# Patch embedding in float32 products, weight passes on ScalarE and gate exponentials on GpSimd, in an eight-core ViT layer

## Chip, cores and metric

The kernel runs on all 8 cores of one Trainium2 chip. Every core takes 16 of the 128 images and the cores exchange nothing. The metric is the device time in microseconds of the slowest core; for the kernel before it is the median of 3 runs.

## What is computed

```python
h = patches(x) @ W.T + b                      # 768 -> 256
h = h + attention(layernorm(h))               # local and global branch, 8 heads of 16 each
h = h + ffn(layernorm(h))                     # silu(gate) * up, down; 256 -> 1024 -> 256
...
combined = concat([local_out, repeat(global_out, 4)])
gate_w = softmax(combined @ w_gate + b_gate)  # over 2 values for each token
return concat([gate_w[..., 0:1] * local_out, gate_w[..., 1:2] * global_out])
...
scale = 1.0 / clip(mean(abs(w)), 1e-05)       # for each of the three FFN weights
wq = clip(round(w * scale), -1.0, 1.0) / scale
```

An image gives 196 tokens, so one core has 3,136 rows. Both attentions are causal; the global one works on groups of four tokens.

## The kernel before

The rows are cut into 25 tiles of 128 (the last has 64), t = 0 to 24. Attention works on 20 **slots**: the 16 images, and after the first image of each four a global slot for the four together. The FFN goes by tiles again.

The order of the work is written out by hand for each engine: behind the definitions of its steps stands a list of several hundred calls, and semaphores hold an engine where it would run ahead. DMAs are issued by SyncE alone, in the order of its list.

The steps that the change and the prediction speak of:

- **Embedding of a tile on TensorE.** Tiles 0 to 2 (`embed_direct`, L600): six float32 products of 256 columns with the weight. Each is recorded as two matmuls. Tiles 3 to 24: x and the weight are each held as a rounded high part and the rest, in the format float32r, and there are eighteen products recorded as one matmul each: `embed_high` multiplies `x_hi` by `w_hi` and `w_lo` (L617, L620), `embed_low` multiplies `x_lo` by `w_hi` (L628). The two may stand apart in TensorE's list.
- **The parts of x.** `x_high` (L1918) rounds a tile on ScalarE. `x_low` subtracts on VectorE for tiles 3 to 6 (L2519, a line shared by all its tensor_tensor steps) and on GpSimd for 7 to 24 (L3382). The weight's parts are `w_high` (L1910) and `w_low`. There are four buffers `xt`, and two each of `x_hi` and `x_lo`; a load of x waits until `x_low` of the tile that had its buffer is done.
- **Layernorm 1 of a tile.** `keep_h` and `stats1` on VectorE, `factors1` on GpSimd (L3293 to L3299, with a power for the inverse root, L3296), `normalise1` on ScalarE or GpSimd (L3316), `turn_ln1` on TensorE (L638).
- **q and k.** `project_qk` (L648), `high_part` on ScalarE, `rest_part` on VectorE, `low_part` on GpSimd (L3341, L3344), then six small DMAs for each (`spread_part`), behind which the scores (`score`, L712) wait.
- **FFN weights.** For j = 0 to 2 a 1 MB load, `sum_weight` (L2562), `weight_total` on TensorE (L589), `scale_weight`, and `clip_weight` in three steps on VectorE: scale and min, max into int16, cast to bfloat16.
- **Gate of a batch of three tiles.** `gate_logits` on VectorE, `gate_exp` on ScalarE (L2037), `gate_weights` on VectorE, `gated_add` on GpSimd (L3391, L3395). ScalarE also does the softmax's exponentials (L2006) and the FFN's silu (L2072), and a table load stands where it changes from one to the other.
- **`keep_warm`** (L607): four products of a constant, 20 times, 4 of them ahead of everything and 16 in the last part.

Of the kernel before, what the change touches and what calls it, by code (L numbers as in the profile page):

```python
# [6 lines left out]
F32R = mybir.dt.float32r  # L7
# [7 lines left out]
P = 128  # L15
# [66 lines left out]
XT = 4  # L82
XB = 2
RS = 3
ON_ACT = 7
DIRECT = 3
ON_DVE = 7
# [45 lines left out]
def free(engine, semaphore, value):  # L133
# [7 lines left out]
    w_hi_ready w_lo_ready raw_free raw_sum tot_ps scaled clipped wo_ps wo_ready bo_ready ocb ones_set one_rows_set zeroed  # L141
    ident filled consts key_ones
    xh_ps tok_ps ln1t_ps qk_ps v_ps comp_ps gqk_ps gv_ps s_ps sh_ps st_ps av_ps tb_ps at_ps o_ps z_ps up_ps dn_ps turned0 turned1
    x_hi_ready dn_read ln1_ready ln1t_ready hi_ready v_ready cg_ready ghi_ready gv_ready exp_ready ot_ready aot_ready
# [4 lines left out]
    x_lo_ready ve1_ready nm1_ready rstd1 nb1_ready mid_ready low_ready glow_ready mhi_ready mrest_ready mmid_ready mpart_ready  # L149
# [3 lines left out]
def build(nc, a, out):  # L153
    ctx = ExitStack()
    with ctx:
# [6 lines left out]

        w_hi = sb("w_hi", [P, KP, E], F32R)
        w_lo = sb("w_lo", [P, KP, E], F32R)
# [27 lines left out]
        still = sb("still", [P, 2], BF16)  # L192
        spare = sb("spare", [1, MOMENTS + 1], F32)
# [4 lines left out]
        x_hi = sb("x_hi", [P, XB, KP, P], F32R)  # L198
        x_lo = sb("x_lo", [P, XB, KP, P], F32R)

# [72 lines left out]
        w_tok = pt0[:, :, :, :].rearrange("p b h c -> p (b h c)")[:, 0:KP * E].rearrange("p (k e) -> p k e", k=KP)  # L273
# [36 lines left out]
        def _(sp):  # L310
# [101 lines left out]
            load_tok(2)  # L412
            load_first(0)
            load_tok(1)
            load_first(1)
            load_first(2)
            load_x(1)
            load_x(2)
            load_bias_tok()
            load_x(3)  # L420
            load_qkv()
            load_x(4)
            load_x(5)
            load_x(6)
            load_x(7)
            load_weight(0)
            load_x(8)
            load_proj()
            load_x(9)
            load_comp()  # L430
            load_x(10)
            load_x(11)
            load_weight(1)
# [3 lines left out]
            load_x(13)  # L437
            spread_part(0, True)
            spread_part(1, False)
            spread_global(0, 0, True)  # L440
# [3 lines left out]
            load_x(14)  # L444
            key_ones()
            spread_part(3, True)
            spread_part(2, True)
            place_shifts(0)
            place_shifts(1)
            load_weight(2)  # L450
            spread_part(2, False)
            spread_part(3, False)
            place_shifts(2)
            load_x(15)
            load_x(17)
            load_x(16)
            spread_part(4, False)
            spread_part(5, True)
            place_shifts(3)
# [3 lines left out]
            spread_global(1, 1, True)  # L463
            spread_global(1, 0, True)
            spread_global(1, 0, False)
            load_x(18)
            spread_global(1, 1, False)
            spread_part(6, True)
            spread_part(6, False)
            load_x(20)  # L470
            place_shifts(5)
            spread_part(7, True)
            turn_prod(0)
            load_x(19)
            place_shifts(6)
            spread_part(7, False)
            turn_prod(1)
            turn_prod(2)
            place_shifts(7)
            load_x(22)  # L480
            place_shifts(8)
            store(0)
            load_x(23)
            turn_prod(3)
            store(1)
            load_x(21)
            place_shifts(9)
            turn_prod(4)
            store(2)
            spread_part(8, True)  # L490
            load_x(24)
            turn_prod(5)
            store(4)
            spread_part(9, True)
            spread_part(9, False)
            spread_part(8, False)
            spread_global(2, 0, True)
# [3 lines left out]
            store(3)  # L501
            turn_prod(7)
            spread_global(2, 0, False)
            spread_part(10, True)
            spread_part(11, False)
            turn_prod(8)
            store(5)
            spread_part(10, False)
            spread_part(11, True)
            turn_prod(9)  # L510
            place_shifts(10)
            store(6)
            turn_prod(10)
            place_shifts(11)
            store(9)
            store(7)
            place_shifts(12)
            place_shifts(13)
            turn_prod(11)
# [14 lines left out]
            place_shifts(16)  # L534
            store(8)
            turn_prod(12)
            place_shifts(17)
            turn_prod(13)
            store(10)
            place_shifts(18)  # L540
            place_shifts(19)
            turn_prod(14)
            turn_prod(15)
            store(11)
            turn_prod(16)
            store(13)
            store(12)
# [3 lines left out]
            turn_prod(19)  # L551
            store(15)
            store(16)
            turn_prod(20)
            store(17)
            turn_prod(21)
            store(18)
            turn_prod(22)
            store(20)
            turn_prod(23)  # L560
            store(19)
            turn_prod(24)
            store(21)
            store(22)
            store(23)
# [7 lines left out]
        def _(pe):  # L573
# [17 lines left out]
            def embed_direct(t, b):  # L591
# [16 lines left out]

            def embed_high(t, b):

                pe.wait_ge(S["x_hi_ready"], t - DIRECT + 1)
                n = tile_rows(t)
                o = bank[b][0:n, 0:E]
                for k in range(KP):
# [216 lines left out]
            def up(t, half, b_gate, b_up):  # L831

                pe.wait_ge(S["zt_ready"], t + 1)
                if t == 0:
                    pe.wait_ge(S["clipped"], 4)
# [2867 lines left out]
```

## Time and profile before

| what | value |
|---|---|
| median of 3 runs (lowest, highest) | 339.39 us (339.34, 339.63) |
| the profiled execution's own time | 337.37 us |
| its span on the slowest core (core 6) | 335.7 us |
| spans of its eight cores | 328.0 to 335.7 us |
| TensorE, VectorE, ScalarE, GpSimd busy | 312.5, 270.4, 239.3, 228.4 us |
| embedding products recorded | 36 matmuls direct, 396 with halves |
| ScalarE's table loads | 22 |

A busy TensorE may still be one that works slowly, so the start of one step to the start of the next is the better price of it. Matmuls overlap, and the busy time of a group is no sum of its durations. What one core waits for differs from core to core where DMAs are concerned.

### The profile page before, as it was taken

The page shows a single profiled execution, that of the slowest core. Times are in us where ns is not written, and L with a number is a line of the kernel's source. Part 1 is how long each engine was busy: PE and PEld are TensorE (multiplying, and loading weights), DVE is VectorE, ACT ScalarE, POOL GpSimd, SP SyncE. Part 2 cuts the span into 40 slices and gives each one's busy share as a digit, 9 for nine tenths or more (in the row PEclk, how much of TensorE's full clock was granted, in tenths as well). Part 3 has the DMA queues.
Part 4 walks back from the last instruction along what each step waited for, and adds up shares of the span by engine and source line. Part 5 has one row for each costly group of instructions (what it writes and reads, how often), then busy time and mean ns, then how long its engine had stood idle before and what let it go on. Part 6 is the DMA issues. An engine that isn't in the chain of part 4 may idle for free. (4 is left out here: it accounts for less than half of the span.)

```text
span 335.7 us, 9279 instructions; the slowest of 8 cores (328.0 to 335.7 us)
## 1 busy us (share of the span) xinstructions
PE 312.5 (93%) x3150; PEld 236.3 (70%) x3150; DVE 270.4 (81%) x707; ACT 239.3 (71%) x492; POOL 228.4 (68%) x459
## 2 busy tenths in 40 slices
PE   7799988989998998999999999999998998899788
PEld 3698977768877676777786767788765875645344
DVE  0388697965698989897879999847999899989981
ACT  0447444265467897999889777684898889998862
POOL 6039999784887776678888676878837638458313
PEclk9999999995999999999999999999999999999999
DMA  6876996493444654146245485145336201324343
GB/s 175 211 216 187 318 201 138 94 231 110 88 81 114 133 118 75 38 112 98 63 122 96 116 149 97 53 88 78 68 76 126 51 2 34 78 67 90 86 110 87
DMA packets 57745, 37.55 MB, mean 112 GB/s; under 512 B 37106, under 2 KB 53858, under 8 KB 57314
## 3 DMA queue, kind: packets, MB, share of 16 engines
q1 hardware_dynamic: 57698, 36.95, 48.5%
q8 instruction: 26, 0.43, 0.6%
q14 instruction: 21, 0.17, 0.2%
HBM read 15.02 MB, written 3.21 MB: 54 GB/s over the span
## 5 line engine op out<-in xcount | busy, mean ns | idle before, releaser
L2649 DVE TENSOR_REDUCE nmax<-bank 68x2 f32<-68x392 f32 (+2 forms) x104 | 58.7, 589 | 3.9 <-PE bank L715 2.1
L2006 ACT ACTIVATE pt<-bank 128x392 f32<-128x392 f32 (+2 forms) x112 | 47.8, 471 | 18.9 <-PE bank L755 14.7
L840 PE MATMUL bank<-w_up,zt 128*128 128x512 bf16 (+1 forms) x200 | 49.7, 379 | 3.3 <-ACT zt L2061 2.4
L2072 ACT ACTIVATE sg<-bank,au 128x512 f32<-128x512 f32 (+1 forms) x50 | 33.5, 686 | 7.4 <-PE bank L840 4.5
L2519 DVE TENSOR_TENSOR prod<-bank,sg 128x512 f32<-128x512 f32 (+1 forms) x50 | 33.1, 679 | 2.9 <-ACT sg L2072 2.5
L617 PE MATMUL bank<-w_hi,x_hi 128*128 128x256 f32 (+1 forms) x132 | 34.4, 297 | 1.0 <-ACT x_hi L1918 1.0
L840 PEld LDWEIGHTS bank<-w_up,zt 128*128 128x128 bf16 (+1 forms) x200 | 17.5, 98 | 22.0 <-issue 5.0
L3382 POOL TENSOR_TENSOR x_lo<-xt,x_hi 128x768 fp32r<-128x768 f32 (+1 forms) x18 | 32.5, 1805 | 0.1
L3366 POOL TENSOR_SCALAR_AFFINE_SELECT pt<-pt 128x1024 f32<-128x1024 f32 (+1 forms) x32 | 28.7, 909 | 5.3 <-ACT pt L2006 5.1
L620 PE MATMUL bank<-w_lo,x_hi 128*128 128x256 f32 (+1 forms) x132 | 32.1, 281 | 0.0
L3408 POOL TENSOR_TENSOR res<-res,h 128x256 f32<-128x256 f32 (+1 forms) x25 | 18.3, 736 | 19.9 <-ACT res L2091 19.9
L2082 ACT ACTIVATE p<-prod,pq 128x1024 int16<-128x1024 f32 (+1 forms) x25 | 28.7, 1149 | 3.5 <-DVE pq L2785 3.3
L1918 ACT CAST x_hi<-xt 128x768 fp32r<-128x768 f32 (+1 forms) x22 | 17.9, 819 | 18.0 <-DMA xt<-in_x 16.4
L2780 DVE TENSOR_REDUCE pq<-prod 128x1 f32<-128x1024 f32 (+1 forms) x25 | 30.2, 1208 | 0.6
L848 PE MATMUL bank<-w_dn,ptt 128*128 128x256 bf16 (+1 forms) x200 | 26.0, 273 | 2.8 <-DVE ptt L2792 2.2
L617 PEld LDWEIGHTS bank<-w_hi,x_hi 128*128 128x128 f32 (+1 forms) x132 | 24.6, 186 | 2.0 <-issue 1.3
L3293 POOL TENSOR_TENSOR ve<-mv,eps 128x1 f32<-128x1 f32 (+2 forms) x34 | 6.9, 202 | 27.9 <-DVE mv L2612 22.9
L848 PEld LDWEIGHTS bank<-w_dn,ptt 128*128 128x128 bf16 (+1 forms) x200 | 18.7, 98 | 9.2 <-issue 3.4
L620 PEld LDWEIGHTS bank<-w_lo,x_hi 128*128 128x128 f32 (+1 forms) x132 | 24.6, 186 | 0.2
L3391 POOL TENSOR_TENSOR pr_room<-pr_room,gw 128x256 f32<-128x256 f32 (+1 forms) x25 | 16.9, 674 | 10.5 <-DVE gw L2519 10.5
L607 PE MATMUL bank<-still 128*128 128x512 bf16 x80 | 21.3, 407 | 1.5 <-DVE still L2527 1.0
L3296 POOL TENSOR_TENSOR rs<-ve,half_neg 128x1 f32<-128x1 f32 (+2 forms) x34 | 21.9, 643 | 0.0
(171 smaller groups left out, 882.7 us busy)
## 6 DMA issues: line engine op xcount, KB each, us to landing
xt<-in_x SPq DMA_DIRECT2D x23, 384.0 KB, 6.0
ks<-part SPq DMA_DIRECT2D x48, 98.0 KB, 3.6
qs<-part SPq DMA_DIRECT2D x48, 98.0 KB, 3.6
out<-res SPq DMA_DIRECT2D x24, 128.0 KB, 2.0
gqs<-gpart SPq DMA_DIRECT2D x24, 49.0 KB, 2.2
gks<-gpart SPq DMA_DIRECT2D x24, 49.0 KB, 2.6
prod<-in_ffn_gate SPq DMA_DIRECT2D x1, 1024.0 KB, 9.6
pr_room<-in_ffn_up SPq DMA_DIRECT2D x1, 1024.0 KB, 15.7
```

The lines of the kernel that those rows point to most:

```text
L617: mm(o, x_hi[:, t % XB, k, 0:n], w_hi[:, k, :], start=(k == 0), stop=False)
L620: m = mm(o, x_hi[:, t % XB, k, 0:n], w_lo[:, k, :], start=False, stop=False)
L840: m = mm(bank[b][0:n, :], zt[:, t % 2, k, 0:n], w_up[:, k, c:c + HALF], start=(k == 0), stop=(k == 1))
L848: m = mm(bank[b][0:n, 0:E], ptt[:, t % 2, k, 0:n], w_dn[:, k, :], start=(k == 0), stop=(k == NK - 1))
L2006: act.activation(dst, src, ACT.Exp, scale=HD ** -0.5).then_inc(S["exp_ready"], 1)
L2072: act.activation(sg[0:n, half, :], bank[b][0:n, :], ACT.Silu, scale=au[0:n, s, 0, i:i + 1]).then_inc(S["sg_ready"], 1)
L2082: act.activation(p16[0:n, t % 2, :], prod[0:n, t % 2, :], ACT.Copy, scale=pq[0:n, t % 4, 3:4]).then_inc(S["p16_ready"], 1)
L2519: return dve.tensor_tensor(o, x0, x1, op)
L2649: dve.tensor_reduce(o, i, AX_X, ALU.max, negate=True).then_inc(S["s_read"], 1)
L2780: dve.tensor_reduce(pq[0:n, b, 0:1], prod[0:n, t % 2, :], AX_X, ALU.max, apply_absolute_value=True).then_inc(S["pmax_ready"], 1)
L3366: pool.affine_select(out=m, in_=m, compare_op=ALU.is_ge, fill=0.0, base=0, pattern=[[0, m.shape[1]], [1, m.shape[2]]], channel_multiplier= ...
L3382: pool.tensor_tensor(x_lo[:, t % XB, :, 0:n], xt[:, t % XT, :, 0:n], x_hi[:, t % XB, :, 0:n].bitcast(F32), ALU.subtract).then_inc(S["x_lo_ ...
```

## The change

All 25 tiles are embedded as tiles 0 to 2 were, and the parts of x and of the weight are gone with their steps and semaphores. `xt` has six buffers, freed by the embedding's last product. The weight has a buffer of its own (before it lay in `pt0`). `clip_weight` keeps one VectorE step of two operations; its scaling before and its cast behind go to ScalarE. The gate's exponential is a power of e on GpSimd. The lists of all five engines are written anew; `keep_warm` still occurs 20 times.

```diff
-XT = 4
-XB = 2
+XT = 6
@@ load_x
-                if t - XT >= DIRECT:
-                    sp.wait_ge(S["x_lo_ready"], t - XT - DIRECT + 1)
-                elif t >= XT:
-                    sp.wait_ge(S["tok_ps"], t - XT + 1)
+                free(sp, S["tok_ps"], t - XT + 1)
@@ tensor
-            def embed_direct(t, b):
+            def embed(t, b):
...
-                    mm(o, x_hi[:, t % XB, k, 0:n], w_hi[:, k, :], start=(k == 0), stop=False)
...
-                    m = mm(o, x_hi[:, t % XB, k, 0:n], w_lo[:, k, :], start=False, stop=False)
...
-                    m = mm(bank[b][0:n, 0:E], x_lo[:, t % XB, k, 0:n], w_hi[:, k, :], start=False, stop=(k == KP - 1))
@@ scalar
-                act.copy(x_hi[:, t % XB, :, 0:n], xt[:, t % XT, :, 0:n]).then_inc(S["x_hi_ready"], 1)
-                act.activation(lg[0:n, s, 0:w, :], lg[0:n, s, 0:w, :], ACT.Exp).then_inc(S["lexp_ready"], 1)
+            def scale_raw(j):
+                act.wait_ge(S["scaled"], 3 * j + 3)
+                act.activation(w_raw[j], w_raw[j], ACT.Copy, scale=w_scale[:, j:j + 1]).then_inc(S["raw_scaled"], 1)
+            def cast_weight(j):
...
+                act.copy(dst[j], cl).then_inc(S["weight_cast"], 1)
@@ vector
+                dve.wait_ge(S["raw_scaled"], j + 1)
+                free(dve, S["weight_cast"], j)
+                ts(w_cl, w_raw[j], 1.0, -1.0, ALU.min, ALU.max).then_inc(S["raw_free"], 1)
@@ gpsimd
-                pool.tensor_tensor(x_lo[:, t % XB, :, 0:n], xt[:, t % XT, :, 0:n], x_hi[:, t % XB, :, 0:n].bitcast(F32),
-                                   ALU.subtract).then_inc(S["x_lo_ready"], 1)
+            def gate_exp(b):
+                _, _, s, n, w = batch(b)
+                pool.wait_ge(S["lcen_ready"], b + 1)
+                pool.tensor_tensor(lg[0:n, s, 0:w, :], base_e[0:n, 0:w, :], lg[0:n, s, 0:w, :], ALU.pow).then_inc(S["lexp_ready"], 1)
@@ a piece of SyncE's list
             place_shifts(0)
-            place_shifts(1)
-            load_weight(2)
             spread_part(2, False)
             spread_part(3, False)
+            place_shifts(1)
+            load_weight(2)
             place_shifts(2)
             load_x(15)
-            load_x(17)
-            load_x(16)
```

**GpSimd, where the low parts of the first pairs' q and k are made.** Before (`x_lo` is the subtraction for a later tile):

```order
L3382 TENSOR_TENSOR x_lo<-xt,x_hi 128x768
L3341 TENSOR_TENSOR part<-rest,zero 128x392
L3344 TENSOR_TENSOR part<-rest,part 128x392
L3382 TENSOR_TENSOR x_lo<-xt,x_hi 128x768
L3293 TENSOR_TENSOR ve<-mv,eps 128x1
```

The change, at the same place:

```order
L3204 TENSOR_TENSOR part<-rest,zero 128x392
L3207 TENSOR_TENSOR part<-rest,part 128x392
L3204 TENSOR_TENSOR part<-rest,zero 128x392
L3207 TENSOR_TENSOR part<-rest,part 128x392
L3235 TENSOR_TENSOR gpart<-grest,gpart 128x196
```

Two subtractions for x and a tile's factors stood between the two low parts; now they follow each other.

**ScalarE near its end, where the last two gate exponentials stood among the FFN's steps.** Before:

```order
L2061 CAST zt<-bank 128x256
L2037 ACT_TABLE_LOAD
L2037 ACTIVATE lg<-lg 128x6
L2072 ACT_TABLE_LOAD
L2072 ACTIVATE sg<-bank,au 128x512 x2
L2082 ACTIVATE p<-prod,pq 128x1024
L2072 ACTIVATE sg<-bank,au 128x512 x2
```

The change:

```order
L1988 CAST zt<-bank 128x256
L1999 ACTIVATE sg<-bank,au 128x512 x2
L2018 ACTIVATE res<-bank,pq 128x256
L1980 ACTIVATE z<-pr_room,zq 128x256
L1999 ACTIVATE sg<-bank,au 128x512 x2
L2009 ACTIVATE p<-prod,pq 128x1024
```

Each exponential took a table load ahead of it and one behind; the two pairs are gone. In the whole list 22 table loads become 18.

**ScalarE ahead of attention, where the first weight's scaling is put.** The change, with what each row waits for:

```order
L1831 ACTIVATE part<-bank,w_qkv 128x392 [waits qk_ps]
L1965 ACTIVATE prod<-prod,w_scale 128x2048 [waits scaled]
L1859 COPY lnq<-bank 128x128 [waits v_ps,qk_ps,ln1t_ps]
L1861 COPY lnr<-bank 128x8x32
```

`scaled` comes from VectorE's `scale_weight`, which needs TensorE's `weight_total`; behind the scaling stand the copies of the next tiles' layernorm out of PSUM.

## Rows read from the trace of the kernel before

**Rows 1.** The page: span, busy time of TensorE and its sequence of granted clocks.

```profile
span 335.7 us, 9279 instructions; the slowest of 8 cores (328.0 to 335.7 us)
...
PE 312.5 (93%) x3150; PEld 236.3 (70%) x3150; DVE 270.4 (81%) x707; ACT 239.3 (71%) x492; POOL 228.4 (68%) x459
...
PEclk9999999995999999999999999999999999999999
```

**Rows 2.** Stretches: length, busy PE, PEld, DVE, ACT, POOL, clock, DMA share, GB/s.

```profile
0.00:60.00 60.00, 52.81 (x352) 44.47 (x353) 37.18 (x80) 25.10 (x56) 41.18 (x88) 1.00 0.80 204
...
200.00:240.00 40.00, 39.40 (x498) 32.00 (x500) 31.04 (x86) 28.15 (x70) 30.67 (x69) 1.00 0.42 80
240.00:280.00 40.00, 37.75 (x512) 27.18 (x513) 37.67 (x103) 34.74 (x71) 23.20 (x50) 1.00 0.28 60
280.00:310.00 30.00, 27.42 (x204) 16.85 (x203) 27.99 (x85) 28.32 (x50) 19.29 (x40) 1.00 0.33 72
```

**Rows 3.** Timeline of TensorE, 12 to 31 us: start, length, line, operation.

```profile
12.08 5.45 PE L600 MATMUL bank<-pt,xt 128*128 128x256 f32 x24 [1.51 <-DMA xt<-in_x]
17.18 0.47 PE L617 MATMUL bank<-w_hi,x_hi 128*128 128x256 f32 x1
...
19.50 0.28 PE L617 MATMUL bank<-w_hi,x_hi 128*128 128x256 f32 x1
...
21.63 0.28 PE L617 MATMUL bank<-w_hi,x_hi 128*128 128x256 f32 x1
...
28.05 0.37 PE L617 MATMUL bank<-w_hi,x_hi 128*128 128x256 f32 x1
...
30.26 0.82 PE L648 MATMUL bank<-lnq,w_qkv 128*128 128x392 f32 x2
```

**Rows 4.** What TensorE waited for in the first 60 us: total, times, longest.

```profile
PE bank L617 <- ACT x_hi L1918: 1.0, 3, 0.5
PE bank L638 <- POOL ln L3316: 1.0, 1, 1.0
...
PE bank L589 <- DVE w_sum L2562: 0.8, 1, 0.8
PE bank L638 <- ACT ln L1895: 0.7, 1, 0.7
```

**Rows 5.** The same from 60 to 240 us.

```profile
PE bank L776 <- issue: 1.6, 1, 1.6
PE bank L784 <- POOL pt L3366: 1.4, 2, 0.8
```

**Rows 6.** Groups by shape: busy us, mean ns, idle time before them.

```profile
L3382 POOL TENSOR_TENSOR x_lo<-xt,x_hi 128x768 fp32r<-128x768 f32 x17 | 31.5, 1851 | 0.1
...
L1918 ACT CAST x_hi<-xt 128x768 fp32r<-128x768 f32 x21 | 17.4, 834 | 18.0 <-DMA xt<-in_x 16.4 <-PE bank L620 1.6
...
L2082 ACT ACTIVATE p<-prod,pq 128x1024 int16<-128x1024 f32 x24 | 27.6, 1148 | 1.8 <-DVE pq L2785 1.6
...
L3296 POOL TENSOR_TENSOR rs<-ve,half_neg 128x1 f32<-128x1 f32 x24 | 13.4, 560 | 0.0
...
L3296 POOL TENSOR_TENSOR rs<-ve,half_neg 128x3 f32<-128x3 f32 x8 | 7.3, 916 | 0.0
```

**Rows 7.** Timeline of ScalarE at the last gate exponentials.

```profile
293.94 1.28 ACT L2037 ACT_TABLE_LOAD   x1
295.23 0.21 ACT L2037 ACTIVATE lg<-lg 128x6 f32<-128x6 f32 x1
295.46 1.28 ACT L2072 ACT_TABLE_LOAD   x1
```

**Rows 8.** TensorE alone in stretches: length, busy, clock, DMA share, GB/s.

```profile
74.00:76.00 2.00, 0.55 (x49) 1.00 1.00 266
76.00:78.00 2.00, 1.88 (x23) 0.54 0.83 303
...
82.00:84.00 2.00, 2.00 (x19) 0.75 0.20 56
```

More of the change, by code:

```diff
@@ L953, in _ @@
[L953 to L965 removed]
+            project_qk(2, 1)
+            project_global_values(0, 2)
@@ new lines, in _ @@
+            pe.wait_ge(S["rest_ready"], 2)
+            project_global(0, 0)
+            embed(9, 4)
+            project_qk(3, 5)
+            embed(10, 7)
+            pe.wait_ge(S["h_ready"], 9)
+            score(0, 0, 6)
+            pe.wait_ge(S["grest_ready"], 2)
+            score(0, 1, 0)
+            pe.wait_ge(S["rest_ready"], 3)
+            score(0, 2, 1)
+            pe.wait_ge(S["h_ready"], 10)
+            score(0, 3, 4)
+            pe.wait_ge(S["h_ready"], 11)
+            embed(11, 7)
@@ new lines, in _ @@
+            scores_t(3, 2, 4)
+            pe.wait_ge(S["pr_ready"], 1)
+            scores_t(3, 3, 2)
+            pe.wait_ge(S["s_read"], 26)
+            scores_t(3, 4, 7)
+            pe.wait_ge(S["pr_ready"], 2)
+            weight_total(2, 1)
+            pe.wait_ge(S["pr_ready"], 3)
+            turn_shifts(4, 3)
+            pe.wait_ge(S["exp_ready"], 17)
+            project_qk(6, 5)
+            pe.wait_ge(S["exp_ready"], 18)
+            project_global(1, 0)
+            pe.wait_ge(S["exp_ready"], 19)
@@ new lines, in _ @@
+            score(5, 0, 0)
+            pe.wait_ge(S["exp_ready"], 23)
+            turn_out(3, 6)
+            scores_t(4, 3, 3)
+            pe.wait_ge(S["exp_ready"], 24)
+            score(5, 1, 7)
+            pe.wait_ge(S["gv_ready"], 2)
+            scores_t(4, 4, 1)
+            pe.wait_ge(S["exp_ready"], 25)
+            scores_t(4, 5, 4)
+            pe.wait_ge(S["exp_ready"], 26)
+            project_v(3, 3)
+            pe.wait_ge(S["ao_ready"], 4)
+            project_qk(7, 6)
+            pe.wait_ge(S["exp_ready"], 27)
@@ new lines, in _ @@
+            high_part(3, 5)
+            scale_raw(0)
+            keep_ln1t(7, 1)
+            keep_ln1t(8, 6)
+            keep_ln1t(9, 1)
+            keep_global_values(0, 2)
+            high_part(4, 1)
+            keep_values(0, 3)
+            keep_values(1, 0)
+            cast_weight(0)
+            high_part(5, 7)
+            exp(0, 0, 3)
+            exp(0, 1, 7)
+            exp(0, 2, 5)
+            exp(0, 3, 0)
+            exp(0, 4, 1)
+            exp(0, 5, 3)
+            scale_raw(1)
@@ L2928, in _ @@
+            negated_max(5, 2, 4)
+            negated_max(5, 3, 5)
+            negated_max(5, 4, 1)
+            divide(4, 0)
+            negated_max(5, 5, 6)
+            keep_projections(3, 7)
+            up_scales(0)
+            product(0, 0, 3)
+            product(0, 1, 1)
+            keep_shifts(5, 5)
+            negated_max(6, 0, 7)
             scale_product(0)
+            negated_max(6, 1, 4)
+            keep_projections(4, 3)
+            negated_max(7, 0, 1)
+            keep_projections(5, 7)
@@ L2972, in _ @@
+            negated_max(8, 4, 3)
+            negated_max(8, 5, 5)
+            divide(6, 1)
+            keep_prod_t(2)
+            negated_max(9, 0, 2)
+            negated_max(9, 1, 0)
+            product(3, 0, 3)
+            product(3, 1, 1)
+            keep_shifts(8, 7)
+            scale_product(3)
+            product(4, 0, 3)
+            keep_h(16, 4)
+            product(4, 1, 1)
+            negated_max(9, 2, 2)
             moments1(15)
+            negated_max(9, 3, 6)
+            scale_product(4)
@@ L3519, in _ @@
             low_part(9)
-            scale_back(5)
+            gate_exp(3)
             gated_add(9)
@@ L3567, in _ @@
             split_shifts(14)
+            gate_exp(4)
             cut_future(10, 0)
@@ L3581, in _ @@
             split_shifts(16)
+            gate_exp(5)
+            cut_future(12, 0)
             gated_add(15)
```

3263 lines of the change are left out of this document (1514 added, 1749 removed).

## The prediction

> **What bounds the kernel now.** I read the page first, then the stretches, then TensorE's timeline and waits, and last the places where a wait looked odd. The page [rows 1] gives TensorE 93% of a span of 335.7 us, with VectorE next at 81%. The stretches [rows 2] show that this is two kernels in one. From 200 to 240 us TensorE is busy for 39.40 of 40 us while VectorE has 31.04: there every microsecond more on TensorE moves the end. From 240 to 280 us VectorE has 37.67 of 40, and from 280 to 310 us ScalarE 28.32 and VectorE 27.99 of 30, while part of TensorE's 27.42 is the constant products of `keep_warm`: there TensorE has room. In the first 60 us no engine but TensorE (52.81) is near full.
>
> The profiled execution has 337.37 us, of which 335.7 are the span, and the median of the runs is 339.39. My terms are differences against this execution, and I add their sum to the median. About 0.2% (0.7 us) is what a measurement of this kernel can tell from no change.
>
> **TensorE, added.** Four things have to be read off the timeline [rows 3]. The 24 records of L600 are two tiles in float32; they start at 12.08 and the next product starts at 17.18, so one tile costs 5.10 / 2 = 2.55 us. A tile in halves that nothing interrupts goes from 19.50 to 21.63: 2.13 us. One behind other work goes from 28.05 to 30.26: 2.21 us, so that coming from other work costs 0.08. Most tiles have their low products apart from the high ones and pay that twice, 2.29 us. The change thus costs 0.42 us a tile against the first kind and 0.26 against the last. Most of the 22 tiles are of the last kind, so I take 0.27, which is **+6.0 us**; the ends are 22 x 0.25 = 5.5 and 22 x 0.42 = 9.2 us. All 22 stand ahead of 240 us, in the part where TensorE decides.
>
> The Trainium skill (FP8 and Floating Point Precision, TensorE Precision Notes) says that true FP32 takes "4 passes through PE array". Three rounded products are three passes, so by that rule a tile should grow by a third. On the uninterrupted tile that would be 2.13 / 3 = 0.71 us, and 22 x 0.71 = 15.6 us in all instead of 6.0. The row shows less than the rule makes of it, 2.55 for 2.13, and the sum goes by the row; the rule is the last rival below.
>
> **GpSimd, removed and added.** 18 subtractions of about 1.85 us go [rows 6], some 32.5 us. In the first 60 us GpSimd's 41.18 busy us [rows 2] hold the first seven of them, 13 us, and in its order before, two of them and two tiles' factors stand between the low parts of q and k of the first pair, for which the first scores' DMAs wait. The nine powers of e are new. The rows show a power on one column at 560 ns and on three at 916 ns [rows 6], 178 ns a column, so six cost an estimated 1.45 us; the bounds are 0.92 (as three) and 3.4 (six times 560). That is 13 us on an engine with 9 us idle of every 40, and 1.2 us more for each batch between the logits and `gated_add`. Behind `gate_exp` in GpSimd's list stand `cut_future` and `gated_add`; it waits for VectorE's logits there, which costs nothing as long as the slots' exponentials come later still. I cost it at nothing; without that cover it would be 1.2 us for each of at most 9 batches.
>
> **ScalarE.** 22 roundings of 834 ns go [rows 6], 18 us, and two for the weight. Added are three scalings and three casts over 2,048 columns. The nearest row is one over 1,024 at 1,148 ns [rows 6]; the six lie between 1.15 and 2.3 us each, and as the work goes by columns I take the upper end, 14 us. Four table loads of 1.28 us go, the two pairs around the last gate exponentials [rows 7].
>
> **VectorE.** Four subtractions for x, two for the weight, three scalings and three casts go. I cost them at nothing: they lay ahead of 100 us, and in the first 60 us VectorE has 37.18 busy us [rows 2].
>
> **What this gives back.**
> - *First 60 us.* TensorE waits 1.0 us for `x_hi`, 1.0 for GpSimd's layernorm, 0.7 for ScalarE's and 0.8 for a weight's sum [rows 4]. The first wait no longer exists. The second and third stood behind the subtractions and roundings. The last is a step of its own, and the new order moves it later. Sum 3.5; I take **-2.5 us**, between -1.0 and -3.5. SyncE's queue now loads x deeper ahead: a load waits for the embedding six tiles back and not for GpSimd. The load of `w_qkv` moves behind tile 8's, which waits for the embedding of tile 2; the first `project_qk` comes after four more embeddings, 4 x 2.55 = 10.2 us later, and that covers it.
> - *60 to 240 us.* GpSimd's masking made TensorE wait 1.4 us [rows 5], and GpSimd has less to do ahead of it. ScalarE's 14 us of new passes and the new orders may make other waits. I take **-1.0**, between -2.5 and +2.
> - *Behind 240 us.* The loads that go are 5.1 us in a stretch where ScalarE has only 1.7 us idle of 30. VectorE has 2.0 idle there [rows 2] and its work is the same as before, so it takes over as the bound: I take **-2.0**, between 0 and -4. The Trainium skill (ScalarE: Activation LUTs, What ACT_TABLE_LOAD costs) has about 1.38 us of drain beside each load of 1.28, which would make 10.6 us of it. In the rows the exponential ends at 295.44 and the next load starts at 295.46, and the first load, begun at 293.94, is followed at 295.23 [rows 7]: there is no drain to be had back.
> - *The pause at 74 to 76 us.* In the middle of a global slot's small products TensorE stops for 1.6 us for nothing that the profile shows [rows 5], and then the granted clock is 0.5, the lower of its two levels (1.2 GHz), from 76 to 83 us [rows 1, 8]. At half speed, some 6.8 us lose 3.4, so this place costs 5.0 us on the slowest core; the cores without it end up to 7.7 us earlier [rows 1]. The DMA engines had a share of 1.00 then [rows 8], with the third FFN weight and three tiles of x on their way. The new order puts two spreads ahead of that weight and only one tile of x close behind it, so that the burst is thinner. Whether that ends the pause no row can say: I take half, **-2.5**, between -5.0 and +3.
>
> The sum is 6.0 - 2.5 - 1.0 - 2.0 - 2.5 = **-2.0 us**, 339.4 - 2.0 = **337.4 us**.
>
> **The rivals.**
> - *TensorE alone decides, and its waits only move* (0.28). What speaks for it are the 39.40 of 40 us [rows 2]: the waits ahead of 60 us are small change beside 22 dearer tiles. Then +6.0 stays, the end gives back 2.0, and the result is 343.4 us; with the upper price of a tile 346.6. It decides as soon as the waits and the pause give back less than 4 us together. Against it speaks that the first waits have known causes that the change takes away.
> - *The pause and the lower clock vanish on all cores* (0.17). Then the place gives its 5.0 us and not 2.5, and with the full 3.5 at the start and 2.0 in the middle the sum is 6.0 - 3.5 - 2.0 - 2.0 - 5.0 = -6.5, or 332.9 us. For it: the cores without the pause end at 328.0 [rows 1]. Against: one core of eight is enough to lose it.
> - *ScalarE is held by its first new pass* (0.10). `scale_raw(0)` waits for VectorE's scale, which needs TensorE's total, placed behind six scores. Queued behind it on ScalarE are the copies of three layernorms out of PSUM, for which the next q, k and v wait. If the scale comes later than these copies were due, TensorE loses the pass (2.3 us) and as much again in waiting: 337.4 + 4.6 = 342.0 us. It decides if the pass ends after tile 9's transpose.
> - *The dearer float32 of the four passes* (0.03). Its 15.6 instead of 6.0 us give 347.0. Against it stand the 5.10 us for two tiles [rows 3], and only those: all three float32 tiles of before lie at the start. The rule on passes is that of the Trainium skill (FP8 and Floating Point Precision, TensorE Precision Notes).
> - *The change does nothing in sum* (0.02), 339.4 us: what is given back is just what is paid.
>
> **How the numbers follow.** The forecast has 0.40, and about 2 us either way around 337.4: of this 0.34 lies below 338.7, 0.05 within 0.2% and 0.01 above. With 0.17 of the second rival, faster has 0.51. Within 0.2% lie 0.05, the last rival's 0.02, and 0.04 of the slow ones where they come out mild: 0.11. Slower has the rest, 0.38. The range is 331.0 to 345.0: it holds the forecast, the second and the third rival and most of the first, and leaves out the four passes, the first rival with the upper price of a tile, and the lowest end of the second.
>
> **What would show it.** In the changed kernel's profile a tile's embedding should last 2.5 to 2.6 us from its start to the next step's, and TensorE's busy time rise by 3 to 8 us. Waits of TensorE for layernorms ahead of 60 us should be under 1 us in all. The granted clock should be at its upper level from 70 to 85 us on most cores. Behind 240 us ScalarE should show idle time that it did not have, and VectorE almost none. I am wrong if TensorE waits for ScalarE between 40 and 60 us, if a lower clock shows in a new place, or if a tile costs 2.7 us or more.

## The result and the profile after

The changed kernel takes 342.47 us (median of 9 runs) against 339.34 for the kernel before in the same runs: a ratio of 1.0094, with a 95% interval of 1.0055 to 1.0132. It is slower by 3.2 us, where 2.0 less were forecast: the time lies inside the stated range of 331.0 to 345.0, but the change is slower where it was forecast to be faster. Ratios here, as in all that follows, leave out runs in which one die had a lower clock than the other; one kernel below, a_noexp, has no other runs and so no ratio.

The page of the changed kernel's profile answers to [rows 1]; the low slice of TensorE's clock now lies near 292 us instead of near 80:

```profile
span 338.9 us, 8915 instructions; the slowest of 8 cores (333.8 to 338.9 us)
...
PE 317.9 (94%) x3018; PEld 235.3 (69%) x3018; DVE 259.6 (77%) x695; ACT 226.5 (67%) x461; POOL 203.9 (60%) x451
...
PEclk9999999999999999999999999999999999799999
```

Its stretches (length, busy PE, PEld, DVE, ACT, POOL, clock, DMA share, GB/s) answer to [rows 2]:

```profile
0.00:60.00 60.00, 54.09 (x280) 43.27 (x281) 24.17 (x72) 16.41 (x41) 27.14 (x84) 1.00 0.79 203
...
200.00:240.00 40.00, 40.00 (x497) 32.81 (x500) 29.16 (x81) 25.91 (x65) 30.40 (x64) 1.00 0.33 65
240.00:280.00 40.00, 36.97 (x499) 25.81 (x491) 37.98 (x101) 34.03 (x66) 24.30 (x51) 1.00 0.35 69
280.00:310.00 30.00, 24.83 (x187) 15.80 (x185) 27.37 (x77) 20.75 (x38) 20.80 (x39) 0.94 0.23 53
```

TensorE is now busy for the whole of 200 to 240 us. From 280 to 310 us ScalarE went from 28.32 to 20.75 busy us, and the end came later all the same.

TensorE's timeline on core 1 (start, length, line, operation) answers to [rows 3]. One tile with nothing but a transpose ahead goes from 18.35 to 20.95, the next from 21.16 to 23.76: 2.60 us.

```profile
18.35 2.76 PE L590 MATMUL bank<-w_tok,xt 128*128 128x256 f32 x12
20.95 0.38 PE L606 MATMUL bank<-id_f,ln 128*128 128x128 f32 x2
21.16 2.76 PE L590 MATMUL bank<-w_tok,xt 128*128 128x256 f32 x12
23.76 0.60 PE L606 MATMUL bank<-id_f,ln 128*128 128x128 f32 x4
```

Where did the time come from? I compare the cores that nothing disturbed: core 7 of before (span 328.0) and core 1 of the changed kernel (333.8), the fastest of each. VectorE's first division for slot 13 is a good mark, since VectorE is near full from there on. First row before, second row after (timeline of VectorE):

```profile
231.88 0.24 DVE L2669 RECIPROCAL rden<-bank 128x16 f32<-128x16 f32 x1
```

```profile
233.59 0.25 DVE L2543 RECIPROCAL rden<-bank 128x16 f32<-128x16 f32 x1
```

So up to 232 us the change costs 1.7 us, dearer tiles included, and behind it 4.1 us more, in the stretch where I had forecast 2.0 less. Against that, the slowest core is only 5.1 us above the fastest, where it was 7.7 [rows 1], 2.6 less: 1.7 + 4.1 - 2.6 = 3.2 us. The slowest cores (6 before, 7 after) say the same of the part behind: their division comes at 238.6 and 237.6 us, 0.9 earlier, and the rest takes 4.1 us more.

VectorE's work between that division and its last product, one stretch of each kernel (same columns; before, then after):

```profile
231.90:316.70 84.80, 78.25 (x784) 50.28 (x782) 80.59 (x224) 76.60 (x141) 48.74 (x101) 1.00 0.32 70
```

```profile
233.60:322.10 88.50, 77.40 (x783) 49.93 (x782) 83.95 (x224) 71.26 (x134) 53.30 (x107) 1.00 0.33 70
```

Both hold the same 224 instructions of VectorE, and in both it idles for 4 to 5 us. It is busy 3.4 us longer for the same work. That is the question of the experiments, beside the question what each part of the change costs.

### The profile page after: what moved, and what is told of

Its sections match the earlier page's. It is cut to its first block and busy times, and to the rows that moved or that the text cites. A ratio compares the mean times of both kernels' runs of the same rounds, so it can differ in the third digit from the quotient of the medians.

```text
span 338.9 us, 8915 instructions; the slowest of 8 cores (333.8 to 338.9 us)
## 1 busy us (share of the span) xinstructions
PE 317.9 (94%) x3018; PEld 235.3 (69%) x3018; DVE 259.6 (77%) x695; ACT 226.5 (67%) x461; POOL 203.9 (60%) x451
## 5 line engine op out<-in xcount | busy, mean ns | idle before, releaser
L590 PE MATMUL bank<-w_tok,xt 128*128 128x256 f32 (+1 forms) x300 | 69.3, 381 | 4.2 <-DMA xt<-in_x 3.4
L590 PEld LDWEIGHTS bank<-w_tok,xt 128*128 128x128 f32 (+1 forms) x300 | 54.8, 188 | 13.8 <-DMA xt<-in_x 4.3
L1927 ACT ACTIVATE pt<-bank 128x392 f32<-128x392 f32 (+2 forms) x112 | 46.1, 474 | 12.6 <-PE bank L723 10.1
L808 PEld LDWEIGHTS bank<-w_up,zt 128*128 128x128 bf16 (+1 forms) x200 | 18.2, 98 | 23.0 <-issue 4.8
L3229 POOL TENSOR_SCALAR_AFFINE_SELECT pt<-pt 128x1024 f32<-128x1024 f32 (+1 forms) x32 | 27.9, 889 | 10.4 <-ACT pt L1927 10.4
L2419 DVE TENSOR_TENSOR h<-bank,b_tok 128x256 f32<-128x256 f32 (+1 forms) x25 | 10.5, 419 | 29.6 <-PE bank L590 15.1
L3216 POOL TENSOR_TENSOR mpart<-nmax,zero 128x16 bf16<-128x16 f32 x20 | 4.7, 236 | 27.5 <-DVE nmax L2523 27.5
L690 PE MATMUL bank<-ks,qs 96*68 96x196 bf16 x128 | 19.7, 246 | 0.0
L1831 ACT ACTIVATE ln<-h,nb,rs 128x256 f32<-128x256 f32 x7 | 4.2, 603 | 23.0 <-POOL nb L3162 21.6
L3248 POOL TENSOR_TENSOR h<-h,pr_room 128x256 f32<-128x256 f32 (+1 forms) x25 | 17.2, 689 | 2.0
```

What stands on the lines that cost most here:

```text
L590: m = mm(bank[b][0:n, 0:E], xt[:, t % XT, k, 0:n], w_tok[:, k, :], start=(k == 0), stop=(k == KP - 1))
L808: m = mm(bank[b][0:n, :], zt[:, t % 2, k, 0:n], w_up[:, k, c:c + HALF], start=(k == 0), stop=(k == 1))
L1927: act.activation(dst, src, ACT.Exp, scale=HD ** -0.5).then_inc(S["exp_ready"], 1)
L2419: return dve.tensor_tensor(o, x0, x1, op)
L3229: pool.affine_select(out=m, in_=m, compare_op=ALU.is_ge, fill=0.0, base=0, pattern=[[0, m.shape[1]], [1, m.shape[2]]], channel_multiplier= ...
```

## The experiments

Kernels whose label begins with b_ are the kernel before with one thing changed, those with a_ the changed kernel. Each ratio is to the kernel before on the same chip; the experiments were run on five chips, so two of their kernels are compared through their ratios, and a microsecond told between them has the uncertainty of both. "VectorE's stretch" is from slot 13's division to the end of the last product, worked out from each trace on a core at the upper clock. In one trace of the kernel before it differs from core to core between 84.8 and 85.8 us (busy 80.6 to 80.7), in the changed kernel between 88.3 and 88.4 (busy 83.8) where the clock stays up.

| label | ratio to before (95%) | VectorE's stretch (busy), us |
|---|---|---|
| before | 1 | 84.8 (80.6) |
| b_direct | 1.0223 (1.0192, 1.0253) | 84.7 (80.5) |
| b_pow | 1.0243 (1.0212, 1.0275) | 87.7 (81.0) |
| b_wact | 1.0095 (1.0070, 1.0120) | 84.3 (80.3) |
| b_all | 1.0466 (1.0442, 1.0490) | 87.3 (80.7) |
| b_late | 1.0241 (1.0187, 1.0295) | 86.1 (79.8) |
| b_behind | 1.0290 (1.0256, 1.0323) | 88.0 (81.0) |
| b_dummy | 1.0109 (1.0075, 1.0143) | 85.6 (80.0) |
| b_pow78 | 1.0068 (1.0013, 1.0123) | 86.0 (80.8) |
| b_noexp78 | 1.0043 (1.0018, 1.0068) | 85.3 (80.7) |
| b_nopause | 1.0045 (1.0014, 1.0075) | |
| changed kernel | 1.0094 (1.0055, 1.0132) | 88.4 (83.8) |
| a_exp | 1.0214 (1.0140, 1.0287) | 90.7 (82.7) |
| a_mix | 1.0186 (1.0133, 1.0240) | 88.6 (83.2) |
| a_behind | 1.0248 (1.0217, 1.0279) | 89.2 (83.3) |
| a_wdve | 1.0220 (1.0186, 1.0254) | 89.1 (84.4) |
| a_5k | 0.9997 (0.9969, 1.0026) | 88.3 (83.8) |
| a_noexp | none | 87.8 to 88.3 (83.0 to 83.4) |
| a_shift | 1.0076 (1.0047, 1.0106) | 87.7 (82.6) |
| a_nores | 1.0012 (0.9985, 1.0039) | 87.0 (81.3) |

On the chip of b_noexp78, b_nopause, a_5k and a_noexp at least four cores of each trace also show a granted clock of 0.81 for 10 to 41 us in all. The kernel before had mean clocks of 0.97 to 0.99 on cores 4 to 7 there, so the ratios compare like with like.

### Each part alone in the old lists

b_direct replaces each `embed_high` by the direct product and drops the halves' other steps:

```diff
-            embed_high(7, 7)
-            embed_low(7, 7)
+            embed(7, 7)
```

> The kernel before, its lists unchanged, with all 25 tiles embedded by direct float32 products (each where the product with the high part stood), the halves' steps gone and six x buffers. Theory A (the dearer products of TensorE come through, 22 tiles by 0.26 to 0.37 us): +5.5 to +8, 345 to 347. Theory B (what they cost is given back by the work taken off ScalarE, VectorE and GpSimd, as in the changed kernel up to about 230 us): -1 to +2, 338 to 341. In both, TensorE's pause at 74 to 76 us and the half clock behind it may go, which is worth 2.5 on the slowest core.

1.0223 is +7.5 us: theory A. The dearer tiles come through whole. They cost more than the ratio shows, since in this trace two of eight cores have the lower clock between 74 and 84 us, where before it was five. On the same chip the cores whose clock never fell grow from a median span of 328.8 us to 337.4, by 8.6 us or 0.39 for each of 22 tiles.

b_pow moves the nine exponentials to GpSimd, each ahead of the steps that need it:

```diff
-            gate_exp(0)
             high_global(1, 3)
@@ GpSimd
             split_shifts(4)
+            gate_exp(0)
             cut_future(2, 0)
```

> The kernel before with the nine gate exponentials as powers on GpSimd and nothing else. Theory C (the last part of the changed kernel is longer since GpSimd's power, some 1.35 us, holds VectorE's sum behind it and lengthens the gate's chain on the engine that bounds the last part): +1 to +3. Theory D (the last part is longer by the new orders; the power alone frees ScalarE of four table loads): -2 to 0.

1.0243 is +8.2 us, more than even theory C allowed for, and D is out. At slot 13's division core 6 is 4.1 us behind, and 2.9 more come in VectorE's stretch. The waits of VectorE's gate sum show how (view of the tile `lsum`; before, core 7, then b_pow, core 6):

```profile
L2519 DVE TENSOR_TENSOR lsum<-lg x9: 140/153/827, 88.6 to 298.5; 128x3 f32<-128x3 f32 x8, 64x1 f32<-64x1 f32 x1
...
  ACT lg L2037: 0.8, 2
```

```profile
L2511 DVE TENSOR_TENSOR lsum<-lg x9: 152/165/1040, 88.7 to 305.5; 128x3 f32<-128x3 f32 x8, 64x1 f32<-64x1 f32 x1
...
  POOL lg L3382: 9.1, 8
```

VectorE stands 9.1 us in eight places where it stood 0.8. The first of them, in b_pow's timelines of GpSimd and VectorE:

```profile
87.36 1.34 POOL L3382 TENSOR_TENSOR lg<-base_e,lg 128x6 f32<-128x6 f32 x1 [0.50 <-DVE lg L2511]
88.67 1.73 POOL L3359 TENSOR_SCALAR_AFFINE_SELECT pt<-pt 128x1024 f32<-128x1024 f32 x2
90.50 1.52 POOL L3390 TENSOR_TENSOR pr_room<-pr_room,gw 128x256 f32<-128x256 f32 x1
```

```profile
88.74 1.04 DVE L2511 TENSOR_TENSOR lsum<-lg 128x3 f32<-128x3 f32 x1 [1.08 <-POOL lg L3382]
```

The power takes 1.34 us where ScalarE's exponential took 0.21 [rows 7]; VectorE waits 1.08 us for it with everything queued behind, and TensorE later waits 1.31 us for a `rest` of q (0.32 before) at the scores of slot 5.

b_wact moves scaling and cast of the weights to ScalarE.

> The kernel before with the weights' scaling and cast on ScalarE and one pass on VectorE, nothing else. VectorE loses some 8 us before 105 us, where TensorE is the bound: all theories -1 to +0.5. If ScalarE's passes of 1.9 us hold the scores of the first slots: +1 to +2.

+3.2 us, more than any theory gave. In the median of the cores it is +2.0, and +1.8 among the cores whose clock never fell; the slowest core of the trace has a mean clock of 0.985. How much of the rest is the passes' doing stays open.

b_all has the three together.

> All three parts together in the lists of the kernel before (nothing reordered). Theory D (the new orders cost the last part): below the changed kernel, 338 to 340.5. Theory A and C (the parts themselves cost): at or above the changed kernel, 342 to 346.

+15.7 us, 3.2 less than the three apart. The changed kernel has +3.2, so **the new orders alone give back 12.5 us**. The orders earn, the parts cost: theory D is wrong as stated.

It is right in a smaller place. Slot 13's division comes 14.5 us later than before (246.4 us on core 4) and in the changed kernel 1.7, so the orders earn 12.8 us ahead of it; behind it they lose 1.1 (88.4 against 87.3). VectorE's stretch in b_all (core 0, same columns as above):

```profile
247.20:334.40 87.20, 78.59 (x784) 49.93 (x782) 80.68 (x224) 70.74 (x133) 52.97 (x104) 1.00 0.33 68
```

GpSimd is busy for 53 us there as in the changed kernel, and VectorE for 80.68 us as before. The longer busy time of VectorE thus comes with the new orders and not with the parts. What b_all loses in this stretch, it loses in waits.

### What of the power costs

b_late puts the second half of the gate later in VectorE's list for seven of the nine batches, so that its wait is filled:

```diff
             gate_logits(2)
-            gate_weights(2)
             keep_h(17, 4)
             product(5, 0, 0)
+            gate_weights(2)
             stats1(17)
```

> The kernel before with the nine powers on GpSimd, as in the run that measured 1.0243, and in VectorE's list the second half of the gate one to three steps later for seven of nine batches, so that other work of VectorE lies where it waited. Theory C1 (the cost is VectorE standing at the sum, 9.1 us in 8 waits against 0.8): most of it comes back, 1.003 to 1.012. Theory C2 (the cost is the gate's result coming later for those behind it, or GpSimd's own time with the masks queued behind): it stays, 1.020 to 1.028.

The waits for the power fall from 9.1 to 1.2 us, and the time stays (theory C2). In their place VectorE waits for the mixed h, `stat<-h` (5.4 us in 9 waits instead of 3.4 in 7), as the gate's result now reaches GpSimd later: filling a wait moves it down the same chain.

b_dummy has ScalarE's exponentials as before, and a power that nobody needs on GpSimd:

```diff
+            def spare_pow(b):
+                pool.wait_ge(S["lcen_ready"], b + 1)
+                pool.tensor_tensor(dump[0:n, 0:w, :], base_e[0:n, 0:w, :], base_e[0:n, 0:w, :], ALU.pow)
```

> The kernel before, its gate exponentials on ScalarE as they were, and on GpSimd nine extra powers of a constant into a spare tile, at the places where the run that measured 1.0243 had the gate's (each waits for the same centred logits); nobody waits for them. Theory F (what the power costs is GpSimd's own time: 1.35 us and its wait, with the softmax's masks and the gated sums queued behind): 1.015 to 1.026. Theory G (it is the way of the gate's result through a slower step): 1.000 to 1.008.

1.0109, between the two theories: GpSimd's time is about 3.7 of the 8.2 us, and the longer way of the result is left for the other 4.5.

b_behind puts four powers behind the masks:

> The kernel before with the nine powers on GpSimd, now behind the masks of the slot for batches 0, 1, 4 and 6 (in the run that measured 1.0243 ahead of them). Theory F with TensorE waiting for the masks: 1.010 to 1.018. Theory G (the gate's chain gets longer still by a mask of 1.7 us): 1.022 to 1.035.

1.0290: the chain gets longer and so does the kernel (theory G), although masks come sooner. a_behind does the same to five powers in the new lists.

> The changed kernel with the powers of batches 0, 1, 4, 5 and 6 behind the masks ahead of which they stood, so that VectorE's sum no longer starts just as GpSimd begins a mask. If VectorE's long sums (0.63 us instead of 0.27) make the loss of the last part: 0.999 to 1.006, 1 to 3 us below the changed kernel. If they are a symptom and the gate's chain counts: 1.010 to 1.020.

1.0248, 5 us above the changed kernel: the second case, and more than it allowed for. The tile `lsum` again (a_behind, core 4):

```profile
L2419 DVE TENSOR_TENSOR lsum<-lg x9: 156/162/177, 90.4 to 308.4; 128x3 f32<-128x3 f32 x8, 64x1 f32<-64x1 f32 x1
...
  POOL lg L3261: 11.3, 5
```

No sum is long any more, and VectorE waits 11.3 us for the powers instead: the cure costs more than the illness.

### The last 60 us and ScalarE's table loads

b_pow78 has powers for batches 7 and 8 alone:

> The kernel before with powers for batches 7 and 8 alone. ScalarE loses four table loads in the last 60 us (5.1 us), VectorE waits for two powers of 1.35 and 0.7 us. Theory C (VectorE bounds the last part): +0.5 to +2 us, 1.001 to 1.006. Rival (ScalarE's table loads are on the path there): -0.5 to -2.5 us, 0.993 to 0.999.

b_noexp78 leaves these two exponentials out (tiles 21 to 24 come out with unexponentiated weights):

```diff
             quantise_ln2(20)
             keep_z(19, 4)
-            gate_exp(7)
             silu(18, 0, 5)
```

> The kernel before without the gate exponentials of batches 7 and 8 and their four table loads, nothing in their place (tiles 21 to 24 are mixed with unexponentiated weights). The forecast's term (ScalarE holds the last part, four loads of 1.28 us are worth 2.0): 0.990 to 0.996. Rival (VectorE bounds that part and ScalarE's loads lie beside it): 0.998 to 1.002.

Both are above 1. Even free of charge, the four loads' departure gives nothing, and VectorE's stretch stays at 85.3 us, inside the 84.8 to 85.8 of before. This is the term of the forecast that failed. That b_noexp78 even lies above its rival's 0.998 to 1.002 is not explained.

a_exp puts the nine back on ScalarE in the new lists, a_mix the first seven.

> The changed kernel with its nine gate exponentials back on ScalarE, at the places in its list nearest to where GpSimd's powers ran; nothing else. Theory C (VectorE, in its own order, stands at the gate's sum until GpSimd's power of 1.35 us is done: 2.6 us of waits, and sums of 0.63 us instead of 0.27): 3 to 5 us below the changed kernel, 0.995 to 1.000 of the kernel before. Rival E (the new lists were made round the power and hide it; the four to six table loads that come back, 1.28 us each, cost ScalarE more): 0 to 3 above the changed kernel, 1.009 to 1.018.

> The changed kernel with batches 0 to 6 of the gate on ScalarE and only 7 and 8, whose exponentials cost the kernel before four table loads, as powers on GpSimd. Theory C: like the run with all nine back on ScalarE or up to 1 us better, 0.993 to 1.000 of the kernel before. Rival E: between that run and the changed kernel.

Rival E, with a_exp even above its range: +1.2% and +0.9% over the changed kernel. a_wdve puts the weights' passes back:

> The changed kernel with the weights' passes back on VectorE in three steps (the cast one to six steps later). The mirror of the run that measured 1.0095. If the passes on ScalarE cost the same in either lists: 1.000 to 1.004, below the changed kernel (1.0094). If the new lists were made for them: 1.010 to 1.020.

+1.3% over the changed kernel, a little above the second range, with 4 us lost between 70 and 105 us, where VectorE gets the passes back. The new lists were made round the parts that they carry; taking one out costs as putting one into the old.

a_noexp leaves the powers out altogether (the gate mixes with unexponentiated weights).

> The changed kernel without its nine powers, nothing in their place (the gate mixes with unexponentiated weights). If the powers cost in the new lists what they cost in the old (8 us with their waits): 0.984 to 0.992. If the new lists hide them but for VectorE's 2.6 us of waits and 3 us of long sums: 0.994 to 1.003. If they are hidden whole: 1.006 to 1.012, the changed kernel's 1.0094.

On the die that kept its clock the cores end at 335.3 to 336.3 us, where the changed kernel's ended at 333.8 to 338.7: no gain to be seen. The new lists hide the powers nearly whole, and VectorE's stretch shrinks by at most 0.6 us. Its lost 3.6 us are thus not the powers'.

### TensorE's share and the pause

a_5k leaves one of the six products of tiles 3 to 24 out (the last 128 input columns):

```diff
+                last = KP - 1 if t < 3 else KP - 2
-                for k in range(KP):
+                for k in range(last + 1):
```

> The changed kernel with five of the six products for each of tiles 3 to 24 (the last 128 of 768 input columns left out): 22 times 0.44 us, 9.7 us less for TensorE. If TensorE's time passes through whole in the new lists: 0.978 to 0.985 of the kernel before. If a third is waited away elsewhere: 0.986 to 0.992. If VectorE is the bound: 1.000 or above.

0.9997 is 3.3 us below the changed kernel (1.6 either way) for 9.7 us less of TensorE: about a third comes through. That lies between my second and third case, and far from the whole that comes through in the old lists. By the starts of the same steps the end comes 4.2 us earlier in the median of the cores: 1.7 us of it ahead of 60 us, 2.0 between 180 and 213, and 0.5 near 290.

b_nopause moves the third weight's sum and total behind what TensorE pauses for:

```diff
-            sum_weight(2)
             divide(0, 6)
             stats1(12)
+            sum_weight(2)
```

> The kernel before with the third weight's sum on VectorE behind two steps that TensorE's pause at 74 to 76 us waits for, and its product on TensorE behind two scores. If the pause and the half clock behind it go with that and are worth the forecast's 2.5 us: 0.990 to 0.995. If only where the wait stands moves: 0.998 to 1.003.

1.0045 is above both ranges, and the pause is still there. TensorE alone in that kernel, slowest core (length, busy PE, PEld, DVE, ACT, POOL, clock, DMA share, GB/s):

```profile
74.00:76.00 2.00, 1.18 (x56) 0.84 (x52) 2.00 (x3) 1.02 (x4) 1.79 (x3) 1.00 1.20 152
76.00:78.00 2.00, 0.43 (x15) 0.25 (x15) 1.04 (x3) 0.49 (x1) 0.83 (x3) 0.64 1.04 177
78.00:80.00 2.00, 1.19 (x8) 0.92 (x9) 0.14 (x1) 0.00 (x0) 0.74 (x2) 0.50 1.02 373
```

It stands under a DMA share of 1.0 to 1.2, as before [rows 8]; the weight's sum has no part in it. Whether the DMA burst makes it was not tried.

### Why the same instructions of VectorE last longer

In the changed kernel one instruction on three columns lasted 1.88 us. Its timeline (VectorE, core 1), with the same operation 1.9 us later:

```profile
283.06 0.59 DVE L2616 TENSOR_SCALAR zq<-zq 128x3 f32<-128x3 f32 x1
283.68 0.18 DVE L2618 RECIPROCAL zq<-zq 128x3 f32<-128x3 f32 x1
283.77 1.88 DVE L2422 TENSOR_SCALAR au<-zq,w_inv 128x3 f32<-128x3 f32 x1
...
285.63 0.22 DVE L2422 TENSOR_SCALAR au<-zq,w_inv 128x3 f32<-128x3 f32 x1
```

and GpSimd's at that time:

```profile
282.52 1.73 POOL L3229 TENSOR_SCALAR_AFFINE_SELECT pt<-pt 128x1024 f32<-128x1024 f32 x2
284.22 1.40 POOL L3267 TENSOR_TENSOR res<-res,h 128x256 f32<-128x256 f32 x2
285.58 0.18 POOL L3255 TENSOR_TENSOR pq<-pq,au 128x1 f32<-128x1 f32 x1
```

It starts within the mask and ends with the adds, at 285.65. The short instructions of VectorE's stretch, by group (busy us, mean ns; before, then after):

```profile
L2742 DVE TENSOR_SCALAR zq<-zq 128x3 f32<-128x3 f32 x4 | 1.4, 351 | 0.0
L2522 DVE TENSOR_SCALAR au<-zq,w_scale 128x3 f32<-128x3 f32 x4 | 1.4, 349 | 0.0
...
L2523 DVE TENSOR_SCALAR au<-au,w_inv 128x3 f32<-128x3 f32 x4 | 0.9, 234 | 0.0
...
L2519 DVE TENSOR_TENSOR lsum<-lg 128x3 f32<-128x3 f32 x3 | 0.4, 148 | 0.0
```

```profile
L2606 DVE TENSOR_REDUCE zq<-pr_room 128x1 f32<-128x256 f32 x12 | 4.7, 414 | 0.3
...
L2616 DVE TENSOR_SCALAR zq<-zq 128x3 f32<-128x3 f32 x4 | 2.4, 590 | 0.1
L2422 DVE TENSOR_SCALAR au<-zq,w_scale 128x3 f32<-128x3 f32 x4 | 2.1, 524 | 0.0
L2423 DVE TENSOR_SCALAR au<-au,w_inv 128x3 f32<-128x3 f32 x4 | 1.8, 448 | 0.0
L2419 DVE TENSOR_TENSOR lsum<-lg 128x3 f32<-128x3 f32 x3 | 1.6, 532 | 0.0
```

These four groups have 4.1 us before and 7.9 after. The reductions of 256 columns beside them are the same (413 and 414 ns). The instruction of 1.88 us is of another group, which was long before as well, so it shows what can happen and not where the difference lies:

```profile
L2522 DVE TENSOR_SCALAR au<-zq,w_inv 128x3 f32<-128x3 f32 x8 | 4.0, 496 | 0.0
```

```profile
L2422 DVE TENSOR_SCALAR au<-zq,w_inv 128x3 f32<-128x3 f32 x8 | 4.3, 543 | 0.0
```

a_nores replaces ten of GpSimd's residual adds (tiles 12 to 21 come out without h) by a memset of one column:

```diff
+                if 11 < t < 22:
+                    pool.memset(dump[0:n, t:t + 1], 0.0).then_inc(S["res_ready"], 1)
+                    return
                 pool.tensor_tensor(res[0:n, t % RS, :], res[0:n, t % RS, :], h[0:n, t % NH, :], ALU.add
```

> The changed kernel without GpSimd's residual adds for tiles 12 to 21 (their rows come out without h; a one-column memset takes each add's place). If GpSimd's adds hold VectorE's small instructions and that is the lost tail: VectorE's stretch from slot 13's division to the last product falls from 88.4 to 85 to 86 us, and the time to 1.000 to 1.004 of the kernel before. If the long instructions are only seen beside it: the stretch stays at 88, the time at 1.007 to 1.011.

The same instruction now lasts 0.49 us (core 3), and ends with the mask:

```profile
285.07 0.49 DVE L2423 TENSOR_SCALAR au<-zq,w_inv 128x3 f32<-128x3 f32 x1
```

VectorE's stretch of this kernel, with the columns of the two stretches above:

```profile
234.90:322.00 87.10, 77.03 (x783) 50.00 (x782) 81.33 (x224) 70.99 (x134) 47.98 (x108) 1.00 0.33 69
```

VectorE's busy time in the stretch falls by 2.5 us, and the time to 1.0012, as expected of the held instructions. Nothing of VectorE's work was taken away, so GpSimd's adds do hold it. But the stretch falls by only 1.3 us, to 87.0 where 85 to 86 were expected: 1.2 us come back as idle time of VectorE. The held instructions are thus shown to be a part of the loss, and how much of the rest is theirs stays open. The 2.8 us of the time are no measure of it either: two cores of eight have the lower clock near 290 us here, where the changed kernel has four, and with GpSimd busy for 5.3 us less the kernel may also gain on GpSimd's own way.

a_shift only moves one pair of these adds to where GpSimd was idle:

```diff
             cut_future(15, 1)
-            add_residual(12)
-            add_residual(13)
             scale_back(16)
             scale_back(17)
+            add_residual(12)
+            add_residual(13)
```

> The changed kernel with GpSimd's residual adds of tiles 12 and 13 behind the second scale of tiles 16 and 17, where GpSimd was idle, instead of beside VectorE's scales of tiles 18 to 20 (one instruction of three columns took 1.88 us there). If held instructions are the cause: -1 to -1.7 us on VectorE and 1.004 to 1.007. If not: 1.008 to 1.012.

1.0076, and VectorE's stretch is busy for 1.2 us less and 0.7 shorter (0.4 to 0.7 on five of the six cores at the upper clock, and 0.2 longer on the sixth). The direction is that of the cause; the time moved by 0.6 us, less than expected and within what the two intervals leave open. It is the best full version of the changed kernel here, and no full version was faster than the kernel before.

## Why the prediction missed, step by step

- **TensorE, +6.0.** Too small, though inside its ends of 5.5 and 9.2: in the old lists it is +7.5 by the ratio of b_direct and +8.6 on the cores whose clock never fell, near the price that the forecast had for the uninterrupted tile. A tile has 2.60 us, as said. In the new lists a third of TensorE's time comes through, or a little more (a_5k). The rival of the four passes would make 2.84 us of the tile of 2.13 [rows 3]; the row of 2.60 speaks against it. A float32 product has 2.60 / 6 = 0.43 us and a rounded one 2.13 / 18 = 0.12, 3.7 times less. The Trainium skill (FP8 and Floating Point Precision, TensorE Precision Notes) has 4 passes for true FP32, which these rows come near to.
- **First 60 us and 60 to 240 us, -3.5 together.** At slot 13's division the changed kernel is 1.7 us behind. b_direct, with the dearer tiles in the old lists, is 8.9 behind on its earliest core (240.8 us against 231.9 on core 7 of before), so the other parts and the new orders give 7.2 us back, twice what was forecast. Right in sign, too small in size. On core 1 TensorE waits for no layernorm in the first 60 us, and on no core does it wait for ScalarE between 40 and 60 us, so the third rival did not come about.
- **Behind 240 us, -2.0: the step that failed.** It says that ScalarE's four table loads are in the way and that VectorE, whose "work is the same as before", takes over with little loss. Measured: the loads are worth nothing (b_noexp78, 1.0043), VectorE was near full already (80.6 of 84.8 us), and its same work takes 3.6 us longer in the new order. That GpSimd's operations hold its short instructions is shown for a part of this (a_nores: 1.3 us of the stretch); the rest is open. The part behind slot 13's division has +4.1 instead of -2.0, and these 6.1 us are more than the whole miss (5.2).
- **The powers at nothing.** The size, 1.34 us against an estimate of 1.45, was right. The cost was named as 1.2 us for each batch "without that cover", and b_pow has 0.9 for each of nine: in the old lists there is no cover. In the new ones it is (a_noexp), but the forecast had no way to know that from the trace of before.
- **ScalarE's and VectorE's moved passes at nothing.** They cost 3.2 us in the old lists (b_wact), and in the new lists taking them back costs 4.3 us (a_wdve): again a matter of the list, not of the passes.
- **The pause, -2.5.** It is gone, and the spread of the cores shrinks by 2.6. But a lower clock appeared elsewhere: it is at half in five of eight cores for 3.4 us, four of them near 290 us. VectorE's stretch has 89.1 to 90.2 us on these five and 88.3 to 88.4 on the other three, which is 0.7 to 1.9 us more. In the slowest core TensorE waits 1.2 us for GpSimd's mask and then 0.7 and 0.5 us for ScalarE in the 4 us before it:

```profile
289.00:291.00 2.00, 0.89 (x5) 0.71 (x6) 2.00 (x8) 1.66 (x4) 0.79 (x2) 0.90 0.19 66
291.00:293.00 2.00, 2.00 (x8) 1.37 (x8) 1.97 (x6) 0.64 (x4) 0.00 (x0) 0.50 0.02 4
```

The first rival (343.4 us) has nearly the measured time, but that is luck and not its mechanism: TensorE's waits did give back their share, and the loss lies where TensorE has room.

## What to carry to other kernels

Where several engines follow lists written for each other, a part's price is that of the list around it: the same power costs 8.2 us in one set of lists and about nothing in another, so cost a change of parts and a change of orders as two terms, and expect the first to be dear. Table loads on an engine that looks full cost nothing here, where another engine bounded the stretch; ask which engine's last instruction ends it. And "the same instructions" is no reason for "the same time" on VectorE when the order beside it on GpSimd changes.

## What the runs showed of the hardware

- VectorE's TENSOR_SCALARs and TENSOR_TENSORs on three columns of SBUF, 0.15 to 0.22 us alone, lasted up to 1.88 us beside GpSimd's adds and masks and ended with them. The RECIPROCALs on three columns (0.18 us), the reductions of 256 columns (0.41) and the products that read PSUM (0.68) have the same means in both kernels. The Trainium skill (SBUF — State Buffer, Who interferes with whom) says that the two engines share one pair of ports as an exclusive lock, that `tensor_scalar` and a `tensor_tensor` with both inputs in SBUF can contend for it and `tensor_reduce` on trn2 never does, and that the engine that comes second "fully blocks". The traces agree, and show that an instruction can be held through a mask and both of the adds behind it.
- GpSimd's power on 128x6 takes 1.34 us, on 64x2 0.70; on one and three columns it had 560 and 916 ns [rows 6].
- Ten instructions fewer on the bounding engine's neighbour (a_nores) went with 2.8 us less; 22 products fewer on TensorE, the busiest engine of the page at 94%, with 3.3 us less.
